# Two-layer graph network on one core: 24 groups of edges sorted, 21 of them summed densely in layer 1 and all 24 in layer 2, with the tables in a ring of three

### What does this kernel compute?

```python
h = jnp.maximum(_layernorm(x), 0.0)
# layer 1: one of two matrices for each edge, by its type
Xs = h[src]
msg = jnp.where((edge_types == 0)[:, None], Xs @ W_data.T + b_data, Xs @ W_control.T + b_control)
x = x + relu(segment_sum(msg, dst, 12500) + (h @ W_self.T + b_self))
h = jnp.maximum(_layernorm(x), 0.0)
# layer 2: one number for each edge
g = jnp.tanh((h @ gate_w[0, :128])[dst] + (h @ gate_w[0, 128:])[src] + gate_b[0])
yn = jnp.tanh(edge_weight * yes_weight + (1.0 - edge_weight) * no_weight)
e = (g + yn) * 0.5 * d[dst] * d[src]          # d = 1/sqrt(degree)
x = x + segment_sum(h[src] * e[:, None], dst, 12500)
```

### Which lines change?

The kernel sorts 24 groups (1,480 tiles) instead of 22. Groups 7, 15 and 23 (in sorting order) have no dense part in layer 1: their tiles are fetched there, like the ungrouped ones. So layer 1 has 21 dense groups (1,296 tiles, 2,058 cells) and 240 steps of fetches instead of 232, and layer 2 has 24 (2,352 cells) and 217 steps instead of 232. The sort runs at an even pace over layer 1, no longer group by group beside the dense groups. The tables lie in a ring of three instead of two, and the target of an edge in its group is worked out group by group with one more instruction of VectorE.

```diff
-RUNS = ((21, 62), (1, 58))
-SIZE = [n for count, n in RUNS for _ in range(count)]
-NG = len(SIZE)
+RUNS = ((20, 62), (1, 56))
+MORE = ((2, 62), (1, 60))
+LATER = (7, 15, 23)
+PSIZE = [n for count, n in RUNS + MORE for _ in range(count)]
+NG = len(PSIZE)
+NG0 = sum(count for count, _ in RUNS)
+EARLY = [g for g in range(NG) if g not in LATER]
+PLACE = [EARLY.index(g) if g in EARLY else NG0 + LATER.index(g) for g in range(NG)]
+SIZE = [PSIZE[p] for p in PLACE]
+PBEG = [sum(PSIZE[:p]) for p in range(NG + 1)]
+POS = [PBEG[p] for p in PLACE]
+DT0 = PBEG[NG0]
...
+SM0 = (TM - DT0) // TG
 SM = (TM - DT) // TG
-NCT = DT // TG
+NCT = DT0 // TG
...
     ends = [0, 18]
-    rest = SM - ends[1]
-    ends += [ends[1] + v for v in spread(rest, NG)[1:]]
+    ends += [ends[1] + v for v in spread(SM0 - ends[1], NG0)[1:]]
     cells = [0] * ends[1]
-    for g in range(NG):
-        cells += [g * NB + v for v in spread(NB, ends[g + 2] - ends[g + 1])[:-1]]
-    stop = [0, ends[1] - AHEAD + 1] + [ends[g + 1] - AHEAD for g in range(1, NG)]
-    tiles = []
-    for g in range(NG):
-        tiles += [GBEG[g] + v for v in spread(SIZE[g], stop[g + 1] - stop[g])[:-1]]
-    tiles += [DT] * (SM + 1 - len(tiles))
...
+    for d in range(NG0):
+        cells += [d * NB + v for v in spread(NB, ends[d + 2] - ends[d + 1])[:-1]]
+    first, last = ends[1] - AHEAD + 1, ends[NG0] - AHEAD
+    tiles = spread(GBEG[1], first)[:-1]
+    tiles += [GBEG[1] + v for v in spread(DT - GBEG[1], last - first)[:-1]]
+    tiles += [DT] * (SM0 + 1 - len(tiles))
...
-        TABS = BASEF[:, 0:2 * TW].rearrange("p (a w) -> p a w", a=2)
+        TABS = BASEF[:, 0:3 * TW].rearrange("p (a w) -> p a w", a=3)
...
-            for s in range(SM):
+            for s in range(SM0):
                 if s >= S:
                     eng.wait_ge(m_pe, s - S + 1)
                 for j in range(TG):
-                    t = DT + s * TG + j
+                    t = DT0 + s * TG + j
                     fetch((s % S * TG + j) * D, D, t0rows, IDX[:, t:t + 1], m_g[s % S], 16)
...
             def table_out(g):
                 eng.wait_ge(q_tab, GBEG[g + 1])
-                if g >= 2:
-                    eng.wait_ge(q_st, 16 * (g - 1))
-                    eng.wait_ge(q_oh, (g - 1) * NB)
-                    eng.wait_ge(q_tr, g - 1)
-                eng.activation(TABS[:, g % 2, NB:TW], PS[:, 7, 0:PW], ACT.Identity).then_inc(q_te, 1)
+                if g >= 3:
+                    eng.wait_ge(q_st, 16 * (g - 2))
+                    if g - 3 in EARLY:
+                        eng.wait_ge(q_oh, (EARLY.index(g - 3) + 1) * NB)
+                    eng.wait_ge(q_tr, g - 2)
+                eng.activation(TABS[:, g % 3, NB:TW], PS[:, 7, 0:PW], ACT.Identity).then_inc(q_te, 1)
...
-                eng.tensor_copy(CV[:, h % 2, 0, n], BLK16[:, GBEG[h]:GBEG[h + 1]]).then_inc(q_gf, 1)
-                eng.scalar_tensor_tensor(CV[:, h % 2, 1, n], DST16[:, GBEG[h]:GBEG[h + 1]], float(PACK),
-                                         CODE16[:, GBEG[h]:GBEG[h + 1]], ALU.mult, ALU.add).then_inc(q_gf, 1)
+                at, p = slice(POS[h], POS[h] + SIZE[h]), PLACE[h]
+                eng.tensor_copy(CV[:, h % 2, 0, n], BLK16[:, at]).then_inc(q_gf, 1)
+                eng.tensor_scalar(CV[:, h % 2, 1, n], DST[:, at], BGF[:, p:p + 1], float(PACK),
+                                  ALU.subtract, ALU.mult).then_inc(q_gf, 1)
+                eng.wait_ge(q_gf, 3 * h + 2)
+                eng.tensor_tensor(CV[:, h % 2, 1, n], CV[:, h % 2, 1, n], CODE16[:, at], ALU.add).then_inc(q_gf, 1)
```

More of the change, by code:

```diff
@@ L48 @@
 AHEAD = 7
-YAHEAD = 9
 LATE = 3
@@ L58 @@
 USTEP = 15
-NQUAD = -(-NG * NB // QC)
+NQUAD = [-(-n * NB // QC) for n in (NG0, NG)]
 KO, KU, KR, KH, KP = 3, 2, 3, 4, 4
@@ L75, in plan @@
     ends = [0, 18]
-    rest = SM - ends[1]
-    ends += [ends[1] + v for v in spread(rest, NG)[1:]]
+    ends += [ends[1] + v for v in spread(SM0 - ends[1], NG0)[1:]]
     cells = [0] * ends[1]
-    for g in range(NG):
-        cells += [g * NB + v for v in spread(NB, ends[g + 2] - ends[g + 1])[:-1]]
-    stop = [0, ends[1] - AHEAD + 1] + [ends[g + 1] - AHEAD for g in range(1, NG)]
-    tiles = []
-    for g in range(NG):
-        tiles += [GBEG[g] + v for v in spread(SIZE[g], stop[g + 1] - stop[g])[:-1]]
-    tiles += [DT] * (SM + 1 - len(tiles))
-    return ends, cells + [NG * NB], tiles, stop, spread(NCT, SM)
+    for d in range(NG0):
[4 more added lines that the diff above has]
+    tiles += [DT] * (SM0 + 1 - len(tiles))
+    stop = [0] + [min(s for s in range(SM0) if tiles[s] >= GBEG[g + 1]) for g in range(NG)]
+    for d in range(1, NG0):
+        assert stop[EARLY[d] + 1] <= ends[d + 1] - AHEAD + 1
+    return ends, cells + [NG0 * NB], tiles, stop, spread(NCT, SM0)
 ENDS, CELL, TILE, STOP, CNTS = plan()
 CELL1 = spread(NG * NB, SM)
-UNIT = [0] + spread(NH + 1, USTEP) + [NH + 1] * (SM - USTEP)
+UNIT = [0] + spread(NH + 1, USTEP) + [NH + 1] * (SM0 - USTEP)
 DECODE = [s + 2 for s in STOP[1:]]
@@ L98, with chunk_at @@
 LOADAT = [8, 10] + [12 + 5 * n // 2 for n in range(2, NB // CB)]
-SCALEAT = [(NG - 1) * NB + 20 + 5 * n for n in range(NB // CB)]
-FIXAT = [(NG - 1) * NB + 26 + 5 * n for n in range(NB // CB)]
+SCALEAT = [(NG0 - 1) * NB + 20 + 5 * n for n in range(NB // CB)]
+FIXAT = [(NG0 - 1) * NB + 26 + 5 * n for n in range(NB // CB)]
+CHUNKS = NG0 * NH
+def chunk_at(s):
+    return CELL[s] // HB + 6
+WEIGHTSAT = {max(4, chunk_at(STOP[g - 1])): g for g in range(2, NG)}
+TABSAT = {chunk_at(DECODE[g] + 1): g for g in range(NG)}
 UNITS = [(g, GBEG[g] + j, min(4, SIZE[g] - j)) for g in range(NG) for j in range(0, SIZE[g], 4)]
@@ L139, in gnn_program @@
         DS0 = sb("DS0", [128, NQ], i32)
-        BASE = sb("BASE", [128, 4 * TW // 2 + 2 * GT + NB], i32)
+        BASE = sb("BASE", [128, 3 * TW + 2 * GT], i32)
         G = sb("G", [128, S * TG * W1])
@@ L216, in gnn_program @@
         CODE16 = YN[:, HT:2 * HT].bitcast(i16)
-        DST16 = YN[:, 2 * HT:3 * HT].bitcast(i16)
-        HTE = 3 * HT
+        HTE = 2 * HT
         CV = YN[:, HTE:HTE + 4 * GT].rearrange("p (g a w) -> p g a w", g=2, a=2)
@@ L221, in gnn_program @@
         YG = YN[:, HTE + 4 * GT:HTE + 6 * GT].rearrange("p (g w) -> p g w", g=2)
-        HTE += 6 * GT
+        HTE = max(HTE + 6 * GT, 2 * CB * 128)
         RB0 = YN[:, HTE:HTE + 64 * HB * RT].bitcast(i16).rearrange("p (a w) -> p a w", a=RT)
         HTE += 64 * HB * RT
+        BGF = YN[:, HTE:HTE + NG]
         RB0Q = RB0.rearrange("p (q a) w -> p q (a w)", a=2)
@@ L232, in gnn_program @@
         OWN = WS[0:NB, :]
-        RANKS = BASEF[:, 588:588 + 2 * GT].rearrange("p (a w) -> p a w", a=2)
-        RJ = BASEF[:, 588 + 2 * GT:588 + 2 * GT + NB]
+        RANKS = BASEF[:, 3 * TW:3 * TW + 2 * GT].rearrange("p (a w) -> p a w", a=2)
         OT0 = NX[:, 0:1536].bitcast(bf16).rearrange("p (q a w) -> p q a w", q=3, a=2)
@@ L340, in passes0 @@
                                   skip_runtime_bounds_check_because="it is computed as 1 or NPASS")
-        FLAGS = ENDS[NG]
+        FLAGS = ENDS[NG0]
         def landings(s):
@@ L353, in main_full @@
         def main_full(n, s):
-            return 16 * TG * (s // S + 1 + n * -(-(SM - s % S) // S))
+            return 16 * TG * (s // S + 1 + n * -(-(SM0 - s % S) // S))
         def units(slot):
@@ L365, in pairs_in, with row_chunks @@
         def pairs_in(c):
-            return 16 * (-(-(NG * NH - c % RT) // RT) + c // RT + 1)
-        def row_chunks(u):
-            return 2 * (u // 3 + 1) - (u == NQUAD - 1) * (NG * NH % 2)
+            return 16 * (-(-(NG0 * NH - c % RT) // RT) + c // RT + 1)
+        def row_chunks(n, u):
+            return 2 * (u // 3 + 1) - (u == NQUAD[n] - 1) * ((NG0, NG)[n] * NH % 2)
         def rows_in(n, u):
-            last = NQUAD - 1 - (NQUAD - 1 - u) % 3
-            return 16 * (units(u % 3) + n * row_chunks(last) + row_chunks(u))
+            last = NQUAD[0] - 1 - (NQUAD[0] - 1 - u) % 3
+            return 16 * (units(u % 3) + n * row_chunks(0, last) + row_chunks(n, u))
         def cell_bank(k):
@@ L441, in weights @@
             def weights(h):
-                eng.dma_start(EWG[:, 0:SIZE[h]], ew[:, GBEG[h]:GBEG[h + 1]]).then_inc(q_ew, 16)
+                eng.dma_start(EWG[:, 0:SIZE[h]], ew[:, POS[h]:POS[h] + SIZE[h]]).then_inc(q_ew, 16)
             eng.wait_ge(s_q, 11)
@@ L472, in rows_ahead0 @@
                 if part == 0:
-                    eng.wait_ge(q_rs, 16 * (g + 1))
-                code_rows(RB0[:, c % RT, :], g, 0, part, q_rb[c // 2 % 3])
+                    eng.wait_ge(q_rs, 16 * (EARLY[g] + 1))
+                code_rows(RB0[:, c % RT, :], EARLY[g], 0, part, q_rb[c // 2 % 3])
             for c in range(LEAD):
                 rows_ahead0(c)
-            for c in range(NG * NH):
+            for c in range(CHUNKS):
                 g, part = c // NH, c % NH
@@ L484, in _ @@
                    .then_inc(q_tc[c % RT], 16)
-                if c + LEAD < NG * NH:
+                if c + LEAD < CHUNKS:
```

(122 more changed lines are left out.)

6 lines of the change are left out of this document (4 added, 2 removed).

### Where does the old version spend its time?

The page is one execution under the profiler, slowest core; times in us unless marked ns, Lnnn a source line. Parts: engine busy times, 40 slices in busy tenths (PEclk is TensorE's granted clock), DMA queues, the critical chain, the costliest instruction groups (busy, mean ns, idle before and its releaser), DMA issues. The chain is left out here.

```text
span 5112.4 us, 127762 instructions
## 1 busy us (share of the span) xinstructions
PE 4547.2 (89%) x32461; PEld 3407.3 (67%) x32461; DVE 4184.4 (82%) x15822; ACT 3618.6 (71%) x12524; POOL 3701.2 (72%) x3789
## 2 busy tenths in 40 slices
PE   6579999999999999999877888898898888888886
PEld 4357777777777677777665666666666666666665
DVE  6889999999999899999886777777777777777776
ACT  5568878878878788878655666666666666666663
POOL 6777777777777777767726777777777777777774
PEclk9579999999999999999988999999999999999998
DMA  8768888888888888888965666666666666666666
GB/s 264 231 211 277 272 268 277 271 266 276 274 261 277 260 274 275 270 266 278 343 196 144 147 149 150 147 150 146 150 150 148 149 149 149 150 147 148 148 149 175
DMA packets 864845, 1077.80 MB, mean 211 GB/s; under 512 B 142043, under 2 KB 649727, under 8 KB 863615
## 3 DMA queue, kind: packets, MB, share of 16 engines
q1 hardware_dynamic: 734979, 817.49, 53.1%
q0 software_dynamic: 119296, 248.37, 19.9%
q10 hardware_dynamic: 9852, 3.76, 0.3%
HBM read 1007.82 MB, written 61.27 MB: 209 GB/s over the span
## 5 line engine op out<-in xcount | busy, mean ns | idle before, releaser
L629 POOL DMA_INDIRECT G<-t,IDX x3712 | 3604.9, 971 | 1233.6 <-issue 1109.4
L769 ACT ACTIVATE OHF<-PS 128x384 bf16<-128x384 f32 x2156 | 1055.0, 490 | 312.7 <-PE PS L1005 281.8
L1017 PE MATMUL PS<-CDST,OHF 128*128 128x256 bf16 x6468 | 1063.4, 274 | 10.5 <-DVE CDST L1395 4.8
L1151 PEld LDWEIGHTS PS<-HTB,NX 128*128 128x128 f32 x4312 | 802.2, 195 | 153.8 <-issue 49.2
L866 ACT ACTIVATE ST<-PS,MV 128x1 f32<-128x1 f32 x2156 | 560.4, 260 | 476.5 <-issue 227.9
L1151 PE MATMUL PS<-HTB,NX 128*128 128x129 f32 x4312 | 884.7, 288 | 10.9 <-DMA HTB<-t 10.3
L1017 PEld LDWEIGHTS PS<-CDST,OHF 128*128 128x128 bf16 x6468 | 632.5, 98 | 327.7 <-ACT OHF L769 18.4
L885 ACT ACTIVATE OWF<-PS,ST 128x128 f32<-128x128 f32 x2156 | 769.4, 357 | 0.2
L1159 PE MATMUL PS<-CDST,OWF 128*128 128x256 f32 x1728 | 598.0, 429 | 118.5 <-ACT OWF L885 89.5
L877 ACT ACTIVATE ST<-ST,BASE 128x1 f32<-128x1 f32 x2156 | 613.3, 284 | 3.2
L1395 DVE TENSOR_SCALAR CDST<-IO,BASE 128x256 bf16<-128x256 int16 x2156 | 595.1, 301 | 15.5 <-PE PS L1017 13.7
(11 more groups left out here) (252 smaller groups left out, 8229.9 us busy)
## 6 DMA issues: line engine op xcount, KB each, us to landing
HTB<-t SPq DMA_DIRECT2D x1078, 132.0 KB
HTB<-t0s SPq DMA_DIRECT2D x360, 384.0 KB
OWF<-t0s SPq DMA_DIRECT2D x360, 384.0 KB
NX<-t0s SPq DMA_DIRECT2D x358, 384.0 KB
YN<-rows SPq DMA_DIRECT2D x1078, 64.0 KB
NX<-rows SPq DMA_DIRECT2D x1078, 64.0 KB
G<-t,IDX POOLq DMA_INDIRECT x3712
t0s<-HTB SPq DMA_DIRECT2D x25, 384.0 KB
```

The costliest lines, as they stand in the source:

```text
L629: eng.indirect_dma_start(out=G[:, k:k + width], out_offset=None, in_=table, in_offset=bass.IndirectOffsetOnAxis(ap=at, axis=0)).then_inc(s ...
L769: eng.activation(X0[:, k % KX, :, :].rearrange("p n w -> p (n w)"), PS[:, cell_bank(k), 0:384], ACT.Identity).then_inc(q_ev, 1)
L1017: ins = eng.matmul(PS[:, 4, 0:DW], X0[:, k % KX, n, :], CD0[:, k % KD, :], start=b == 0 and n == 0, stop=b == NB - 1 and n == 2)
L1151: eng.matmul(cell_slot(k), OT1[:, k // QC % 3, col:col + 128], TC1[c % RT][:, k % HB, 0:D + 1], start=True, stop=True).then_inc(d_ga, 1)
```

### How long did it take before?

| | us |
|---|---|
| median of 3 runs (lowest to highest) | 5122.68 (5117.24 to 5128.29) |
| the profiled execution's own time | 5114.21 |
| its span in the profile | 5112.4 |
| TensorE busy (PE) | 4547.2 (89%) |
| VectorE busy (DVE) | 4184.4 (82%) |
| GpSimd busy (POOL) | 3701.2 (72%) |
| ScalarE busy (ACT) | 3618.6 (71%) |
| chain that ended last: POOL line 629 / issue | 33% / 11% of the span |

### What happened to the run time?

Faster: a run takes 1.3% less time than it did.

| | before | after |
|---|---|---|
| median, us | 5125.49 | 5059.55 |
| ratio (95% interval) | | 0.9871 (0.9854 to 0.9888) |
| span of the profiled execution, us | 5112.4 | 5050.9 |

The account below looks back on a forecast made before the run. The prediction took GpSimd's fetches to bound layer 2 and TensorE layer 1, where GpSimd would take over. 150 us less, 20 back for collisions and 20 for layer 1, gave about 110 us less: 5010 us, range 4965 to 5065.

Parts of the forecast that it names:

- layer 2 waits for the fetches: Layer 2: GpSimd's fetches set the pace at 10.0 to 10.1 us a step; 15 of 232 steps fewer save about 150 us.
- the standing time takes in the added cells but for 20 us: Layer 2: standing time, about 2 us of VectorE and 1.2 us of TensorE a step, roughly absorbs added cells; collisions cost 20 us.
- TensorE gives way to GpSimd in layer 1: Layer 1: TensorE's load falls 0.2 us a step or more, GpSimd sets 10.2 to 10.4 us; layer some 20 us longer.
- The opposite case that was named: TensorE sets layer 2 at 10.5 us a step (35 us less), layer 1 stays at 10.6 (85 more): 5173 us; slower 0.06.

### Why the forecast of less time was right, and its size too large

**Main cause.** The change moves 120 edge tiles of layer 2 from fetching to dense sums, so layer 2 has 217 steps of eight fetches instead of 232. The steps had been paced by GpSimd's fetches at 10.08 us, so the 15 that fell away were worth 151 us. But the dense sums of two more groups raise the cells from 9.3 to 10.8 a step, and at that load another limit comes up: TensorE and ScalarE hand each cell back and forth (`gather1` on TensorE, gate and evacuation on ScalarE, `apply1` on TensorE) in a loop of 1.77 us for two cells. At 0.88 us a cell, and with the rest of some 0.9 us around the strip (the sum of a step's fetched tiles), a step now takes 10.46 us, and 217 x 0.38 = 82 us of the 151 went back. Layer 2 came out 70 us shorter, layer 1 was 9 us longer, and the kernel 66 us faster (ratio 0.9871, 0.9854 to 0.9888). With `apply1` four cells behind `gather1` instead of three, and nothing else changed, the loop opened: GpSimd's wait for slots in a stretch of 1000 us fell from 50.0 to 1.8 us, a step of layer 2 went back to 10.14 us, and the kernel took 4982.64 us (0.9729 of the kernel before, 0.9713 to 0.9746). The same edit in the kernel before gave nothing (0.9998, 0.9987 to 1.0008). So the loop, not TensorE's work, took back the second half of the gain, and only at the new load.

**That layer 2 waits for the fetches: right before the change, no longer after it.** The prediction read 795 fetches with nothing but issue time between them and priced 15 steps at 150 us. The steps that went were worth that; but those that stayed no longer ran at the pace of the fetches.

**That the standing time takes in the added cells but for 20 us: wrong, by 62 us.** This is the term that was mis-sized: 82 us instead of 20. It priced a cell by TensorE's busy time, under 0.95 us (its own quotient, 882.83 over 920, is 0.96), and set it against the 1.2 us a step in which TensorE stood. Even by these figures 1.5 more cells are up to 1.4 us, some 0.2 us a step or over 40 us in all more than the standing time, and not 20. And busy time is no price here. With the longer distance TensorE handed on a cell in as little as 0.65 us. In the loop of 0.88 us, 0.35 us passed from a `gather1` to the `apply1` behind it, against 0.22 to 0.30, which is the wait for ScalarE; and 0.53 us from that `apply1` to the next `gather1`, against 0.43, which no run here explains. The modelled ends run over both, so they look busy. With the longer distance in the kernel before, nearly the same products in the same time showed 812.61 us busy instead of 882.83.

The profile's timeline before the change held the answer. Where TensorE caught up after a stall, two cells took 1.76 us:

```profile
4004.19 0.39 PE L1151 MATMUL PS<-HTB,NX 128*128 128x129 f32 x2
4004.70 0.70 PE L1159 MATMUL PS<-CDST,OWF 128*128 128x256 f32 x2
4005.24 0.39 PE L1151 MATMUL PS<-HTB,NX 128*128 128x129 f32 x2
4005.46 0.66 PE L1159 MATMUL PS<-CDST,OWF 128*128 128x256 f32 x2
4005.95 0.39 PE L1151 MATMUL PS<-HTB,NX 128*128 128x129 f32 x2
```

At that pace 10.8 cells are 9.5 us, and with 0.9 us around the strip the step comes to 10.4 us, above the 10.08 of the fetches. The total wait of `apply1` for ScalarE (91.4 us, 153 times) does not show it: the prediction took it to be a wait for the fetches passed on, and with the longer distance in the kernel before TensorE still stood 146.8 us behind ScalarE's evacuations.

The Trainium skill says of a TensorE instruction that its reported end is estimated from its size and not observed (Perfetto Trace Analysis, Tensor Engine Instruction (MATMUL, LD_WEIGHTS)); the trace agrees, with 6059 products in 881.43 us of busy time against 5895 in 978.17.

That a product whose operands are ready stands behind one that waits is the other half of the loop: in the kernel after, `gather1` follows by 0.53 to 0.54 us an `apply1` that waited, and in the run with a distance of two cells, where `apply1` started 0.84 us late, the `gather1` behind it started late with it. The Trainium skill says that matmuls stay in program order and only weight loads are pulled ahead (TensorE: Matmul & The Clock Gate, Step-by-step: what each phase is for); the timelines of these runs agree.

**That TensorE gives way to GpSimd in layer 1, at 10.2 to 10.4 us a step, for 20 us in all: right, and 11 us too careful.** A step went from 10.65 to 10.33 us, GpSimd's wait for TensorE from 41.7 to 2.7 us in 1000, and eight more steps cost 9 us. The measured time lies 5 us below the upper end of the range; without these 11 us it would have been above it, so that the range held is in part luck.

**The opposite case that was named, 10.5 us a step in layer 2 with layer 1's steps unchanged at 10.6: half of it came true.** Layer 2 ran at 10.46 us a step, though for another reason than TensorE's work. Its price was mis-summed: 217 steps of 10.5 us are 2279 us against 232 of 10.08, or 2339, so 60 us less and not 35; 70 were measured. Layer 1 did not stay at 10.6, and that kept the total below the time before.

**The ring of three tables and the added instruction:** with the groups of before in the new code the kernel took 5112.55 us (0.9988, 0.9978 to 0.9997), so these bring about 6 us by themselves. GpSimd's wait for TensorE in layer 1 stayed at 38.9 us in 1000 there, so the shorter steps of layer 1 come from the regrouping or from the even pace of the sort; how much from each stays open.

### What carries over to other kernels?

When a change takes work off the engine that sets the pace and loads the others, price them by the period that they can hold, which one sees where they catch up after a stall, and not by their busy share. Follow one item through both engines in the timeline: if the period of two items equals a round trip between them, it is the distance in their order that limits, and one item more of distance opens the loop. A distance that is ample at one load can be the limit at 17% more, and the test for it, one constant, cost nothing in the kernel where it wasn't (0.9998).

### What was not expected of the hardware?

TensorE's busy share went the wrong way as a measure of load: 98% in the slower variant and 88% in the faster one with 3% more products. And with `apply1` two cells behind `gather1`, where TensorE waited 0.84 us of every 2.49 us, the granted clock, which had fallen to 0.50 ahead of layer 2 as in the kernel after, stayed there through layer 2's steps, so that the strip products, 273 ns at the median in the kernel after, took 421 ns. In the kernel after it was back at 1.00 within some 10 us of the first strip. That the waits held it down is a reading that no run tested alone; but the clock accounts for the longer products, and so for a round trip of 2.49 us instead of 1.77.
